# Probabilities turned as two row tiles into two PSUM banks, copied by VectorE and ScalarE

## The diff under test

In local attention each transpose now takes 64 of the 128 query rows; the two row halves go to two PSUM banks, with all 8 heads in each. VectorE copies one bank, ScalarE the other. The bank is taken from the sums of the norms, which now use the ring of the projections and run in one piece; the squares have 8 buffers where there were 6. GpSimd normalizes an item in one instruction. The mask is added by two 64-row matmuls in blocks 1 to 3, and the output projection and its addition move behind. In latent attention the same halves are turned, and the value products read the two halves as one operand of two pieces.

```diff
 # local attention: PE
-            def turn(i, c):
-                pe.wait_ge(s["norm"], 2 * i + c + 1)
-                if c == 1:
-                    pe.wait_ge(s["ptd"], 2 * i + 1)
...
-                for k in range(4):
-                    mm = pe.transpose(pt_ps[0:KB, k * P:(k + 1) * P], m.pr[:, i % 2, 2 * c + k // 2, k % 2, :], m.ident)
+            def turn(i):
+                pe.wait_ge(s["norm"], i + 1)
+                if i:
+                    pe.wait_ge(s["ptd"], i)
+                    pe.wait_ge(s["pta"], i)
...
+                for hd in range(2 * PH):
+                    for u in range(2):
+                        rows = slice(u * QB, (u + 1) * QB)
+                        mm = pe.transpose(pt_ps[u][0:KB, hd * QB:(hd + 1) * QB], m.pr[rows, i % 2, hd // 2, hd % 2, :],
+                                          m.ident[rows, rows])
                 mm.then_inc(s["turn"], 1)
...
                 for a in range(2):
-                    pe.matmul(scored[:, a, :], m.ident16, m.mlocal[:, 1 if t else 0, :], start=True, stop=False,
-                              skip_group_check=True)
+                    if t:
+                        rows = slice(a * QB, (a + 1) * QB)
+                        pe.matmul(scored[:, a, :], m.pair16[rows, :], m.mlocal[rows, 1, :], start=True, stop=False,
+                                  skip_group_check=True)
+                    else:
+                        pe.matmul(scored[:, a, :], m.ident16, m.mlocal[:, 0, :], start=True, stop=False,
+                                  skip_group_check=True)
...
 # order of the PE queue in a step
                 if item(i - 1):
-                    turn(i - 1, 0)
-                if t == 2 and h >= 1:
-                    project(h - 1)
+                    turn(i - 1)
                 if made and t < 2:
                     proj(g, 3 * t + 2)
+                if made and t == 2:
+                    sums(g)
                 if made and t == KT - 1:
                     turn_norms(g)
-                if item(i - 1):
-                    turn(i - 1, 1)
-                if made and t in (1, 2):
-                    sums(g, t - 1)
...
                 if made and t < 2:
                     proj(g, 3 * t + 4)
+                if t == 2 and h >= 1:
+                    project(h - 1)
...
 # DVE (one bank) and ACT (the other, ahead of the exponentials of the next item)
-                dve.tensor_copy(m.pt[0:KB, c, :], pt_ps[0:KB, :]).then_inc(s["ptd"], 1)
+                dve.tensor_copy(m.pt[0:KB, 0, :], pt_ps[0][0:KB, :]).then_inc(s["ptd"], 1)
...
+            def probs_t(i):
+                act.wait_ge(s["turn"], i + 1)
+                if i:
+                    act.wait_ge(s["pv"], 2 * i)
+                act.activation(m.pt[0:KB, 1, :], pt_ps[1][0:KB, :], ACT.Copy).then_inc(s["pta"], 1)
...
+                if item(i - 1):
+                    probs_t(i - 1)
                 if item(i):
                     exps(i)
...
 # POOL
-                    normed(i, 0)
-                    normed(i, 1)
+                    normed(i)
...
 # latent attention: PE
                 for a in range(2):
                     for kt in range(qt + 1):
-                        mm = pe.transpose(pt_ps[a][:, kt * P:(kt + 1) * P], m.pr[:, n % RING, a, kt * P:(kt + 1) * P],
-                                          m.ident)
+                        at = (a * KT + kt) * HP
+                        for u in range(2):
+                            rows = slice(u * HP, (u + 1) * HP)
+                            mm = pe.transpose(pt_ps[u][:, at:at + HP], m.pr[rows, n % RING, a, kt * P:(kt + 1) * P],
+                                              m.ident[rows, rows])
...
-                                       m.pt[:, n % 2, a, kt * P:(kt + 1) * P], start=(kt == 0), stop=(kt == qt),
+                                       m.pt[:, n % 2, :, (a * KT + kt) * HP:(a * KT + kt + 1) * HP],
+                                       start=(kt == 0), stop=(kt == qt),
```

More of the change, by code:

```diff
@@ L94, in _ @@
             dve.tensor_copy(m.ident16, m.ident)
+            for z in range(2):
+                dve.tensor_tensor(m.pair16[:, z * 64:z * 64 + 64], m.ident[:, 0:64], m.ident[:, 64:P], ALU.add)
             dve.tensor_copy(m.mcausal, m.mcausal_f)
@@ L575, in local_attention @@
                "part", "rt", "rtev", "bc", "unit", "v", "vev", "vb0", "vb1", "score", "mx", "nm", "exp", "ri",
-               "norm", "turn", "ptd", "pv", "atev", "wo", "out") as (block, s):
-        s_ps, a_ps, n_ps, pt_ps, pv_ps = m.ps2[0], m.ps[2:5], m.ps[5], m.ps[6], m.ps[7]
-        v_ps = pt_ps
+               "norm", "turn", "pta", "ptd", "pv", "atev", "wo", "out") as (block, s):
+        s_ps, a_ps, pt_ps, pv_ps = m.ps2[0], m.ps[2:5], m.ps[5:7], m.ps[7]
+        v_ps = pt_ps[1]
         scored = s_ps[:, :, 0:PH * KB]
         def ring(g, use):
-            return a_ps[((NU + 3 + PH) * g + use) % 3]
+            return a_ps[((NU + 4 + PH) * g + use) % 3]
         def swap(n):
@@ L592, in steps @@
         def steps():
-            for i in range(-KT, NI + KT - 1):
+            for i in range(-KT, NI + KT):
                 h, t = divmod(i, KT)
@@ L648, in turned_parts @@
                     dve.wait_ge(s["bc"], PH * g)
-                dve.tensor_copy(m.rnT, ring(g, NU + 2).bitcast(BF16)[0:6 * PH, 0:T]).then_inc(s["rtev"], 1)
+                dve.tensor_copy(m.rnT, ring(g, NU + 3).bitcast(BF16)[0:6 * PH, 0:T]).then_inc(s["rtev"], 1)
             def scale(g, pl):
@@ L654, in scale @@
                 dve.wait_ge(s["sum"], NU * g + 2 * pl + 2)
-                dve.tensor_tensor(key, ring(g, NU + 3 + pl), key, ALU.mult).then_inc(s["unit"], 1)
+                dve.tensor_tensor(key, ring(g, NU + 4 + pl), key, ALU.mult).then_inc(s["unit"], 1)
             def negmax(i):
@@ L670, in row_sums @@
                 if i >= 2:
-                    dve.wait_ge(s["norm"], 2 * (i - 1))
+                    dve.wait_ge(s["norm"], i - 1)
                 dve.reciprocal(m.ri[:, i % 2, :], m.rsum[:, i % 2, :]).then_inc(s["ri"], 1)
-            def probs_t(i, c):
-                dve.wait_ge(s["turn"], 2 * i + c + 1)
+            def probs_t(i):
+                dve.wait_ge(s["turn"], i + 1)
                 if i:
-                    dve.wait_ge(s["pv"], 2 * i + c - 1)
-                dve.tensor_copy(m.pt[0:KB, c, :], pt_ps[0:KB, :]).then_inc(s["ptd"], 1)
+                    dve.wait_ge(s["pv"], 2 * i - 1)
+                dve.tensor_copy(m.pt[0:KB, 0, :], pt_ps[0][0:KB, :]).then_inc(s["ptd"], 1)
             def add(h):
@@ L682, in add @@
                 dve.wait_ge(s["wo"], h + 1)
-                dve.tensor_tensor(m.xn[:, here], ring(h + 2, NU), m.xn[:, here], ALU.add).then_inc(s["out"], 1)
+                dve.tensor_tensor(m.xn[:, here], ring(h + 2, NU + 1), m.xn[:, here], ALU.add).then_inc(s["out"], 1)
             for i, h, t, g in steps():
@@ L697, in _ @@
                     reciprocal_norms(g)
-                if item(i - 1):
-                    probs_t(i - 1, 1)
+                if t == KT - 1 and h >= 1:
+                    add(h - 1)
                 for n in units[1:early]:
@@ L718, in shifted @@
                 if r >= 2:
-                    pool.wait_ge(s["norm"], 2 * KT * (2 * r - 2))
+                    pool.wait_ge(s["norm"], KT * (2 * r - 2))
                 elif r:
@@ L725, in shifted, with normed @@
                 pool.wait_ge(s["xs"], 2 * r + 2)
-            def normed(i, c):
+            def normed(i):
                 pool.wait_ge(s["ri"], i + 1)
-                probs = m.pr[:, i % 2, 2 * c:2 * c + 2, :, :].rearrange("p l a k -> p (l a) k")
-                pool.tensor_tensor(probs, probs, m.ri[:, i % 2, 4 * c:4 * c + 4].unsqueeze(2).to_broadcast([P, 4, KB]),
+                probs = m.pr[:, i % 2, :, :, :].rearrange("p l a k -> p (l a) k")
+                pool.tensor_tensor(probs, probs, m.ri[:, i % 2, :].unsqueeze(2).to_broadcast([P, 2 * PH, KB]),
                                    ALU.mult).then_inc(s["norm"], 1)
@@ L790, in square @@
                 act.wait_ge(s["a"], u + 1)
-                if u >= 6:
-                    act.wait_ge(s["ss"], (u - 6) // 4 + 1)
-                act.activation(m.sqs[:, u % 6, :], ring(g, n), ACT.Square).then_inc(s["sq"], 1)
+                if g:
+                    act.wait_ge(s["ss"], g)
+                act.activation(m.sqs[:, n, :], ring(g, n), ACT.Square).then_inc(s["sq"], 1)
             def roots(g):
-                act.wait_ge(s["ss"], 2 * g + 2)
+                act.wait_ge(s["ss"], g + 1)
                 if g:
                     act.wait_ge(s["nt"], g)
-                act.activation(m.nrm, n_ps, ACT.Sqrt, bias=m.zcol).then_inc(s["sd"], 1)
+                act.activation(m.nrm, ring(g, NU), ACT.Sqrt, bias=m.zcol).then_inc(s["sd"], 1)
             def values(g, t):
@@ L811, in exps @@
                 if i >= 2:
-                    act.wait_ge(s["turn"], 2 * (i - 1))
+                    act.wait_ge(s["turn"], i - 1)
```

(67 more changed lines are left out.)

9 lines of the change are left out of this document (3 added, 6 removed).

## What the kernel has to compute

```python
# local: for 8 rows of 512 tokens, 6 layers, 16 heads
q = rotary(l2norm(q) * qs); k = rotary(l2norm(k) * ksc)
sim = einsum('bhwie,bhwje->bhwij', bq, bk2) * 8.0      # 32 queries, 64 keys
sim = where(mask, -max, sim)
attn = softmax(sim, -1)
out = einsum('bhwij,bhwje->bhwie', attn, bv2)          # then @ Wo
...
# latent: for 8 rows, 16 heads
att = einsum('bqhd,bkhd->bhqk', q, k) * 64 ** -0.5
att = softmax(where(causal, att, -inf), -1)
y = einsum('bhqk,bkhd->bqhd', att, v)                  # then @ w_out
```

## The kernel as it stood

| | before |
|---|---|
| time, median of 3 | 6573.17 us (6541.88 to 6576.48) |
| profiled execution | 6577.87 us |
| its span | 6576.1 us |
| PE busy | 5439.9 us (83%) |
| PEld busy | 2819.6 us (43%) |
| DVE busy | 3681.7 us (56%) |
| ACT busy | 3589.0 us (55%) |
| POOL busy | 2129.2 us (32%) |
| mean granted PE clock | 0.909 of full speed |

### One profiled run, no edit

One profiled execution on the slowest core, in us unless ns is written; L12 is line 12 of the kernel. 1 busy time (PEld: TensorE's weight loads), 2 busy tenths in 40 slices (PEclk: granted clock), 3 DMA queues, 4 the chain that ended last, 5 costly groups with the idle time before them and its releaser, 6 DMA issues. The chain is left out here.

```text
span 6576.1 us, 125347 instructions
## 1 busy us (share of the span) xinstructions
PE 5439.9 (83%) x45264; PEld 2819.6 (43%) x45264; DVE 3681.7 (56%) x6840; ACT 3589.0 (55%) x10253; POOL 2129.2 (32%) x2065
## 2 busy tenths in 40 slices
PE   7997888888888888888888888888887339989983
PEld 3223444344444444344444444444443115545562
DVE  4225666466656666466655666466656654434432
ACT  3785666466655666366655666466653015545520
POOL 0113443144423444144422444044430024253313
PEclk8998999899989999899989999899988569999996
DMA  0003332132312323133222333132320000000036
GB/s 19 1 1 104 98 94 80 55 97 89 99 63 76 98 90 94 41 99 98 93 72 63 93 94 99 32 107 89 98 86 1 0 32 1 1 3 1 1 102 65
DMA packets 264601, 415.78 MB, mean 63 GB/s; under 512 B 43602, under 2 KB 86121, under 8 KB 262016
## 3 DMA queue, kind: packets, MB, share of 16 engines
q1 hardware_dynamic: 259152, 399.82, 19.6%
q0 software_dynamic: 4784, 7.45, 1.3%
HBM read 53.12 MB, written 11.53 MB: 10 GB/s over the span
## 5 line engine op out<-in xcount | busy, mean ns | idle before, releaser
L816 ACT ACTIVATE pr<-banks,nm,rnl 128x96 f32<-128x96 f32 x3072 | 1275.6, 435 | 638.7 <-DVE nm L665 638.4
L730 POOL TENSOR_TENSOR pr<-pr,ri 128x384 f32<-128x384 f32 x768 | 618.3, 826 | 1958.7 <-DVE ri L672 1958.7
L856 PE MATMUL banks<-xs,wqkv 128*128 128x512 f32 x1536 | 863.0, 659 | 75.7 <-POOL xs L724 66.2
L660 DVE TENSOR_REDUCE mx<-banks 128x8 f32<-128x768 f32 x384 | 367.7, 957 | 885.1 <-PE banks L920 885.1
L935 PE MATMUL banks<-ident,pr 128*96 128x128 f32 x3072 | 488.7, 283 | 319.1 <-DVE pt L678 295.0
L793 ACT ACTIVATE sqs<-banks 128x512 f32<-128x512 f32 x768 | 452.7, 608 | 436.4 <-PE banks L856 436.4
L816 ACT ACTIVATION_READ_ACCUMULATOR pr<-banks,nm,rnl 128x1 f32 x3072 | 642.0, 209 | 0.0
L952 PEld LDWEIGHTS banks<-pt,vb 96*64 96x64 f32 x12288 | 434.4, 141 | 428.5 <-issue 257.9
L952 PE MATMUL banks<-pt,vb 96*64 96x64 f32 x12288 | 540.5, 233 | 74.6 <-DVE pt L678 74.6
L615 DVE TENSOR_TENSOR t<-banks,rot 128x512 f32<-128x512 f32 x768 | 519.0, 676 | 110.6 <-ACT sqs L793 110.6
L935 PEld LDWEIGHTS banks<-ident,pr 128*96 128x96 f32 x3072 | 312.8, 128 | 585.3 <-issue 539.0
(11 more groups left out here) (287 smaller groups left out, 8582.5 us busy)
## 6 DMA issues: line engine op xcount, KB each, us to landing
t<-t SPq DMA_DIRECT2D x1536, 128.0 KB, 2.1
vb<-vst SPq DMA_DIRECT2D x192, 384.0 KB, 4.3
vb<-vst SPq DMA_DIRECT2D x192, 256.0 KB, 3.6
vb<-vst SPq DMA_DIRECT2D x96, 128.0 KB, 4.3
wqkv<-p_Wqkv SPq DMA_DIRECT2D x7, 1536.0 KB, 9.1
wup<-p_wup SPq DMA_DIRECT2D x16, 512.0 KB, 4.4
rot<-c_rot SPq DMA_DIRECT2D x7, 1024.0 KB, 7.4
vb<-vst SPq DMA_DIRECT2D x96, 64.0 KB, 4.1
```

The lines of the kernel that those rows point to most:

```text
L660: dve.tensor_reduce(m.mx, scored.rearrange("p a (l k) -> p l a k", k=KB), AX.X, ALU.max, negate=True)\
L730: pool.tensor_tensor(probs, probs, m.ri[:, i % 2, 4 * c:4 * c + 4].unsqueeze(2).to_broadcast([P, 4, KB]), ALU.mult).then_inc(s["norm"], 1)
L816: last = act.activation(m.pr[:, i % 2, pl, a, :], s_ps[:, a, pl * KB:(pl + 1) * KB], ACT.Exp, bias=m.nm[:, i % 2, 2 * pl + a:2 * pl + a + ...
L856: pe.matmul(ring(g, n), m.wqkv[:, col:col + P], m.xs[:, g // 2 % 2, :], start=True, stop=True)\
```

## On the chip

The edit cost 2.0% of the run time.

The changed kernel takes 6695.7 us (6690.5 to 6699.9) where the kernel before, in the same comparison, takes 6569.8 us: ratio 1.0196, 95% interval 1.0178 to 1.0214. It is slower by 126 us. The forecast was 6145 us.

The account below looks back on a forecast made before the run. The prediction took TensorE's in-order queue to set the pace in the local stage. Its sum was 6573 - 260 - 140 - 40 - 50 + 60 = 6143 us, given as 6145 us, range 5970 to 6390.

Parts of the forecast that it names:

- Halved transposes, 140 us: Local attention: row halves running side by side cut an item's turning from 0.90 to about 0.45 us; 140 us counted, 170 at most.
- 260 of 370 us of waits on copies gone: Local attention: TensorE's waits for copies, 295 us in the turning and 75 us at the value products; 260 us counted as gone.
- 60 us for the ScalarE copy and the single normalization: Cost added: turn needs all normalized probabilities (1.61 us GpSimd), ScalarE copies a bank before the next exponentials; 60 us for both.
- The masks, 40 us: Two masks of 0.49 us in 288 items now share the TensorE array: 40 us saved.
- Latent attention, 50 us: Latent attention: about 1280 transposes at half price would give 94 us; 50 us counted, since TensorE also waits for GpSimd.
- The strongest way to the other side, 6740 us: Half transposes run serially at whole price, adding 345 us locally, 188 in latent attention: about 6740 us; slower by over 0.5%: 0.08.

## Looking back

### Why the prediction was wrong

**The main cause.** The change took work from TensorE in local attention, and TensorE's granted clock answered by staying at half (1.2 GHz) for 1017 us of that stage instead of 529 us. Half of TensorE's busy time at half clock is time lost, the rest of its busy time is its work, counted at full clock. In the six layers this work fell from 3019 to 2826 us, by 193 us (128 of it the turning, 43 the masks); the stretches at half clock, which had added 139 us to it, now added 332 us, 193 us more. So the clock took back all the work that the change had saved. Second, TensorE's waits, of which the forecast counted 260 us as gone, rose from 423 to 537 us, and with no work saved these 114 us are the loss of the six layers (3581 to 3695 us; the whole kernel 6569.8 to 6695.7 us).

Most of the added half clock, and of the loss, lies in the last of the four blocks of a group, the one with the chain of the norms and little TensorE work: half clock there rose from 2.3 to 6.2 us per group, and the block from 11.5 to 13.4 us, while the other three together got 0.6 us shorter. That the clock has this price is shown by adding 3.0 us of useless products per group to that block: the clock stayed full there, and the kernel took 6485.7 us, 210 us less. That it is not the waits alone is shown by two runs that took most of the new waits away and kept the halves: with the table of exponentials loaded early the waits were 436 us, with the keys scaled ahead of the row sums 418 us, near the 423 us of the kernel before, yet the six layers took 3644 and 3631 us and not 3581, because the half clock's part rose to 384 and 390 us: of 101 and 118 us of waits taken away, the clock kept about half.

The Trainium skill, page "TensorE: Matmul & The Clock Gate", Part 1, says that "the default state is throttled, and activity releases the throttle". The runs agree: activity alone, without use, brought the half clock of the last block from 6.2 us per group to none.

**What let the clock fall.** Two parts of the change act together. One is the turning in row halves, which takes 0.33 us of TensorE work out of every block. The other is the ScalarE copy: in the last block it stands between a square root and the exponentials, and the load of the table of exponentials, 1.28 us, which used to pass while ScalarE waited for the bias, comes after the bias is ready. The exponentials start 1.27 us after the bias (the negated maxima that they take) and not 0.07; VectorE's row sums and key scaling follow late, and TensorE waits 140 us in all for the scaling, before 29.

With the table loaded early alone that wait fell to 30 us and the kernel took 6639.7 us, but half clock stayed at 1062 us. With the keys scaled ahead of the row sums alone it fell to 18 us and the kernel took 6607.2 us, with half clock at 1055 us. With whole transposes alone half clock fell to 826 us, but the exponentials came later still, the wait grew to 203 us, and the kernel took 6682.8 us. With both it took 6513.9 us, half clock 645 us. The early table is worth 169 us with whole transposes and 56 us with halves: taking the row halves back, with the table early in both, gave 126 us and took half clock from 1062 to 645 us, with 128 us of work put back. The half clock that is left above the 529 us of the kernel before is not explained by these two parts; the halved masks and the new order of the queue were not taken back by themselves.

The page "ScalarE: Activation LUTs" of the Trainium skill, section "What ACT_TABLE_LOAD costs", gives about 1283 ns for the load, which the trace of the changed kernel shows (1.28 us), and 1380 ns for a drain beside it, which it does not: the first exponential begins 0.02 us behind the load.

**Point by point.**

- *Halved transposes, 140 us.* The size was right: at full clock eight whole transposes, put back into the changed kernel, hold TensorE for 0.915 us, sixteen halves for 0.581 us, 384 x 0.33 = 128 us. Its worth was wrong. Taking the 128 us back did not slow the kernel (6682.8 against 6695.7 us). The sum took a microsecond of TensorE work for a microsecond of time, at a clock that does not move, and this step failed.
- *260 of 370 us of waits on copies gone.* This step failed too, and by the larger sum. The wait ahead of the turning did go (293 us in the local layers to none), but TensorE's waits in the four blocks rose from 4.4 to 5.6 us per group, 423 to 537 us in all. The value products now wait 179 us for the copy (before 74), the spreads 140 us for the scaled keys (before 29), the projections 106 us for VectorE's rotary products (before 9), the turned parts 69 us (before 18), the norm sums 52 us for the last squares (before none). TensorE arrived sooner at the same VectorE and ScalarE queues. In the first two blocks VectorE's run of maxima, copy and rotary products is what a shorter TensorE queue meets.
- *60 us for the ScalarE copy and the single normalization.* Too small: in the last block the exponentials came 1.20 us later per group, and TensorE's wait for the scaled keys alone rose by 112 us. The row sums and the scaling behind them were not looked at.
- *The masks, 40 us.* The masks' share of TensorE's queue fell from 0.42 to 0.27 us, 288 x 0.15 = 43 us of work, as counted, and as little use as the rest.
- *Latent attention, 50 us.* The turning lost 1280 x (0.147 - 0.112) = 45 us of TensorE time, and the stage took 900.3 us before, 900.8 us after, at a granted clock of 0.95 and 0.90. The same sum as above gives the reason: work 788 to 735 us, half clock's part 23 to 74 us, waits 89 to 92 us. The clock took the gain here too. No run changed this stage by itself, but in the kernel with the table loaded early, where its code is the same, half clock's part was 57 us and the stage took 889.5 us.
- *The strongest way to the other side, 6740 us.* It named half transposes that run one after another at the price of whole ones. They don't: sixteen take 0.58 us, eight whole ones 0.915. The time came near to that figure for another reason.

**What the change is worth when the clock is up.** With useless work in the last block of both kernels, the changed one took 6485.7 us (ratio 0.986, 0.984 to 0.988) and the one before 6517.1 us (0.9907, 0.9876 to 0.9938). That is about half a per cent, with intervals that just touch, and the first carried 3.0 us of useless work per group and the second 2.1: a small gain, and nothing like the 430 us of the forecast.

What stays open: which of the two parts sets off the fall in a given group, since TensorE's clock was followed in means over all groups; and how much of the new waits the lower clock itself brings.

### What to carry to other kernels

Before work is taken off TensorE, look at the granted clock of the sparsest block of the loop: if it already falls to half there in some rounds, less work may gain nothing or cost time. Useless work put into that block gained here; that useful work moved there would gain as much is likely, but no run shows it. A wait that is removed counts only as far as the next queue allows, so follow what TensorE will meet next, stage by stage. When an instruction is put into ScalarE's queue, check whether it stands between two functions with different tables: a load that was hidden behind a wait may come into the open.

### What the runs showed of the hardware

Added products without use made the changed kernel 3% faster, a little more than expected, and the kernel before 1% faster, as expected. With the table loaded early the longest wait left in front of the fourth spread was 0.6 us, TensorE stood still for 1.71 us in the whole block, and the clock still stood at half for 5.6 us per group.

VectorE's 128x8 product for the bias takes 0.17 us by itself, but up to 1.31 us when GpSimd works. In the changed kernel, timelines of VectorE and of GpSimd:

```profile
1442.90 1.31 DVE L668 TENSOR_TENSOR nm<-mx,rnl 128x8 f32<-128x8 f32 x1
```

```profile
1442.91 1.27 POOL L741 TENSOR_TENSOR xq<-xcsd,t 128x512 f32<-128x512 f32 x1
```

It ends 0.03 us behind GpSimd's product (1444.21 and 1444.18), and the copy that TensorE waits for stands right behind it. The Trainium skill, page "SBUF — State Buffer", section "SBUF: two separate sides", says that VectorE and GpSimd share a pair of ports, which one of them holds for a whole instruction; the trace agrees. Over the run this is much the same before and after (mean 459 and 410 ns), so it explains no part of the difference.
